# Eight experts with gated tokens, a reordered VectorE turn in block attention, and table maxima over ten turns

**Profiler page.** One profiled execution on the slowest core, in us unless ns is written; L12 is line 12 of the kernel. 1 busy time (PEld: TensorE's weight loads), 2 busy tenths in 40 slices (PEclk: granted clock), 3 DMA queues, 4 the chain that ended last, 5 costly groups with the idle time before them and its releaser, 6 DMA issues. The chain is left out here.

```text
span 5270.7 us, 139626 instructions
## 1 busy us (share of the span) xinstructions
PE 4525.9 (86%) x58178; PEld 1950.4 (37%) x58178; DVE 4245.9 (81%) x8678; ACT 2467.9 (47%) x2691; POOL 2037.1 (39%) x2342
## 2 busy tenths in 40 slices
PE   0006999999999999999999999999999987778888
PEld 0001344444433333333444444444444424433443
DVE  9997777877788888888777777778777717778988
ACT  0000455555555555555555555555555565541111
POOL 3206666666621111112666666666667002220000
PEclk9997899999999999999999999999999998879999
DMA  9901000000022222222000000000001010000000
GB/s 386 422 22 52 15 16 16 18 19 18 22 67 84 86 85 84 85 84 67 19 19 20 20 18 16 16 11 11 11 13 24 6 56 24 2 2 14 16 16 18
DMA packets 156202, 263.83 MB, mean 50 GB/s; under 512 B 77176, under 2 KB 103680, under 8 KB 142848
## 3 DMA queue, kind: packets, MB, share of 16 engines
q1 hardware_dynamic: 70912, 118.52, 6.7%
q0 software_dynamic: 74224, 69.66, 5.3%
q10 hardware_dynamic: 10512, 67.44, 3.1%
HBM read 144.87 MB, written 85.26 MB: 44 GB/s over the span
## 5 line engine op out<-in xcount | busy, mean ns | idle before, releaser
L373 DVE TENSOR_REDUCE mx<-M 128x1 f32<-128x512 f32 x4096 | 2701.9, 687 | 627.5 <-PE M L86 600.5
L244 ACT ACTIVATE probs<-S 128x1024 f32<-128x1024 f32 x2048 | 2097.9, 1024 | 1660.5 <-PE S L86 1648.6
L86 PE MATMUL M<-k_stack,q_stack 96*32 96x512 f16 x16384 | 1746.5, 387 | 54.5 <-DVE mx L373 34.9
L86 PE MATMUL S<-q_stack,k_stack 97*32 97x512 f16 x16384 | 1310.5, 379 | 8.2 <-PEq L1681 6.9
L1064 POOL DMA_INDIRECT gval<-in_edge_values,gidx x1024 | 971.1, 948 | 342.7 <-issue 342.7
L304 PE MATMUL O<-probs,v 128*32 128x512 f32 x8192 | 1090.1, 593 | 0.6 <-ACT o_sums L232 0.3
L315 PE MATMUL O<-probs,ones 128*32 128x512 f32 x8192 | 1090.0, 592 | 0.0
L86 PEld LDWEIGHTS M<-k_stack,q_stack 96*32 96x32 f16 x16384 | 507.9, 94 | 1013.4 <-DVE mx L373 635.6
L86 PEld LDWEIGHTS S<-q_stack,k_stack 97*32 97x32 f16 x16384 | 514.0, 97 | 818.1 <-issue 575.7
L838 POOL DMA_INDIRECT slot_table<-ev,idx x640 | 625.0, 977 | 240.5 <-issue 240.5
L634 PE MATMUL M<-mv,gmat 128*128 128x8 f32 x2 | 0.6, 356 | 406.6 <-DVE mv L611 406.6
(11 more groups left out here) (186 smaller groups left out, 3060.8 us busy)
## 6 DMA issues: line engine op xcount, KB each, us to landing
slot_table<-edge_zero ACTq DMA_DIRECT2D x64, 1024.0 KB, 20.2
edge_rc<-in_edges SPq DMA_DIRECT2D x32, 1024.0 KB, 10.3
list<-slot_table POOLq DMA_DIRECT2D x128, 256.0 KB, 3.3
slots<-slot_table POOLq DMA_DIRECT2D x128, 256.0 KB, 3.3
gval<-in_edge_values,gidx POOLq DMA_INDIRECT x1024
x_norm<-in_x SPq DMA_DIRECT2D x62, 256.0 KB
k_stack<-stage SPq DMA_DIRECT2D x384, 32.0 KB
q_stack<-stage SPq DMA_DIRECT2D x384, 32.0 KB
```

What stands on the lines that cost most here:

```text
L86: last = pe.matmul(out[r:r + D, :], stationary[:, r:r + D], moving, **flags)
L244: act.activation(t["probs"][:, (g * self.STEPS + s) % PROBS, :], t["S"][:, s % 2, :], ACT.Exp, scale=SCALE) \
L373: dve.reduce_max(t["mx8"][:, block % 2, row, kc:kc + 1], bank, AX.X).then_inc(self.m_taken, 1)
```

**Old kernel.**

| what | value |
|---|---|
| median of 3 runs | 5269.86 us (5267.77 to 5274.21) |
| profiled execution, its own time | 5272.55 us |
| profiled execution, its span | 5270.7 us |
| PE busy | 4525.9 us (86%) |
| DVE busy | 4245.9 us (81%) |
| ACT busy | 2467.9 us (47%) |
| POOL busy | 2037.1 us (39%) |
| mean granted TensorE clock | 0.971 |

**Task.**

```python
x = _L0_conv_ref(...)                      # 4 heads, 4096 x 4096 scores per image and head
t = _to_tokens(x)
t = t + _L1_attn_ref(_ln_t(t), ...)        # blocks of 32 tokens and their mean, edge bias, gate
t = t + _L1_ffn_ref(_ln_t(t), ...)
...
# attention of layer 1, for every block
scores = where(mask == 0, -1e9, q @ k * scale + w_bias)
combined = softmax(scores) + where(mask == 0, 0, w_bias * gate_w + gate_b)
out = (combined @ v) @ proj_w + proj_b
...
# experts of layer 1, for every token
router_probs = softmax(x @ router_w + router_b)
top_p, top_i = top_k(router_probs, 2)
top_p = top_p / sum(top_p)
expert_out = einsum('bnd,edc->bnec', x, expert_w) + expert_b
out = einsum('bnk,bnkc->bnc', top_p, take_along_axis(expert_out, top_i))
```

**Patch.** It has three parts.

- Experts: the expert product is taken over 512 tokens at once, `ew[x]` stationary and the tokens moving, with the tokens multiplied by their gate first. PE spreads a gate over 128 partitions with an fp16 product of `pick` and the gates, which are split into a high and a low fp16 part; DVE multiplies the tokens by it; PE adds the eight products up in one PSUM bank together with the bias. The gates of the two best experts come from `match_replace` in place of indices, and the softmax's own sum is left out, as the two best are divided by their sum. The gates are turned over with `transpose`. The layer norm's last product moves from DVE to GpSimd, and the loops are unrolled.
- Block attention: DVE's `weights` is split into `normalised_weights` and `mixed_weights`, `shifted_scores` into `read_scores` and `shift_scores`, and the four are interleaved.
- Layer 0: the 256 pieces of the table are taken beside ten turns (8 to 17) instead of eight, and the gather runs beside turns 18 to 31.

Of the experts stage the diff shows the lines that are new; those that they replace stand in the kernel above.

```diff
@@ TableMaxima @@
     TS, BUFS = 4, 4
     PIECES = SLOTS // 128 // TS
-    EACH = PIECES // NCH
-    def __init__(self, nc, ctx, t, table):
-        assert not (self.EACH % self.BUFS or self.PIECES % NCH)
-        self.t, self.table = t, table
+    def __init__(self, nc, ctx, t, table, turns):
+        assert not self.PIECES % self.BUFS
+        self.t, self.table, self.steps = t, table, turns * Attention.STEPS
...
     def dve(self, dve, turn, s):
-        steps = 2 * KT
-        for n in range(turn * self.EACH + s * self.EACH // steps, turn * self.EACH + (s + 1) * self.EACH // steps):
+        at = turn * Attention.STEPS + s
+        for n in range(self.PIECES * at // self.steps, self.PIECES * (at + 1) // self.steps):
             k = n % self.BUFS
@@ block_attention, DVE @@
-        def shifted_scores(s):
+        def read_scores(s):
             small = sm[:, s % 2, :, :]
-            c3 = sc[:, s % 2, :, :, :].rearrange("p k h c -> p (k h) c")
             s4 = sbk.rearrange("p (k h c) -> p k h c", k=QT, h=HEADS)
             at = s % GPI * QT
             dve.wait_ge(s_ready, s + 1)
...
                                                 ALU.mult, ALU.add)
             score.inc(last)
             dve.tensor_reduce(small[:, 0, :], sbk.rearrange("p (t c) -> p t c", c=BS), AX.X, ALU.add).then_inc(s_taken, 1)
+        def shift_scores(s):
+            small = sm[:, s % 2, :, :]
+            c3 = sc[:, s % 2, :, :, :].rearrange("p k h c -> p (k h) c")
             dve.wait_ge(s_taken, s + 1)
             score.sync()
             score.inc(dve.tensor_scalar(small[:, 0, :], small[:, 0, :], SCALE / BS, 1.0, ALU.mult, ALU.add))
...
             score.sync()
             score.inc(dve.tensor_tensor(small[:, 1, :], small[:, 1, :], small[:, 0, :], ALU.max))
             score.sync()
-            score.inc(dve.tensor_tensor(c3, c3, wide(small[:, 1, :]), ALU.subtract))
-            score.sync()
-            dve.tensor_tensor(small[:, 2, :], small[:, 0, :], small[:, 1, :], ALU.subtract).then_inc(shifted, 1)
-        def weights(e):
+            score.inc(dve.tensor_tensor(small[:, 2, :], small[:, 0, :], small[:, 1, :], ALU.subtract))
+            dve.tensor_tensor(c3, c3, wide(small[:, 1, :]), ALU.subtract).then_inc(shifted, 1)
+        def normalised_weights(e):
             small = sm[:, e % 2, :, :]
             c3 = sc[:, e % 2, :, :, :].rearrange("p k h c -> p (k h) c")
-            m3 = mix[:, :].rearrange("p (t c) -> p t c", c=BS)
             dve.wait_ge(exped, e * 2 + 2)
             mixing.inc(dve.tensor_reduce(small[:, 3, :], c3, AX.X, ALU.add))
             mixing.sync()
...
             mixing.sync()
             dve.scalar_tensor_tensor(small[:, 5, :], small[:, 2, :], 1.0 / BS, small[:, 4, :], ALU.mult, ALU.mult) \
                .then_inc(node, 1)
-            mixing.inc(dve.tensor_tensor(m3, c3, wide(small[:, 4, :]), ALU.mult))
+            mixing.inc(dve.tensor_tensor(mix[:, :].rearrange("p (t c) -> p t c", c=BS), c3, wide(small[:, 4, :]), ALU.mult))
+        def mixed_weights(e):
+            m3 = mix[:, :].rearrange("p (t c) -> p t c", c=BS)
             dve.wait_ge(spread, e + 1)
             mixing.sync()
             mixing.inc(dve.tensor_tensor(m3, m3, share[:, :, :], ALU.add))
...
             if g == 0:
                 ln.dve_center(dve, 0, 0)
             if live(e):
-                weights(e)
+                normalised_weights(e)
             if live(s):
-                shifted_scores(s)
+                read_scores(s)
+            if live(e):
+                mixed_weights(e)
+            if live(s):
+                shift_scores(s)
             if live(f):
                 dve.wait_ge(v_ready, f + 1)
@@ experts, names and tensors @@
+    LOW = 32
+    ROWS = LOW + EXPERTS
+    G_SCALE = 4096.0
+    PLACES = 4
     lg = sb("lg", [128, QT, EXPERTS])
+    rest = sb("rest", [128, QT, EXPERTS])
     mx, den = sb("mx", [128, QT]), sb("den", [128, QT])
     best = sb("best", [128, QT, 8])
-    bidx, bidxf = sb("bidx", [128, QT, 8], U32), sb("bidxf", [128, QT, 8])
-    gates = sb("gates", [128, 2, QT, EXPERTS])
-    g2 = sb("g2", [128, QT, EXPERTS])
-    acc = sb("acc", [128, 2, QT, C])
-    gt = sb("gt", [EXPERTS, CH])
+    gates = sb("gates", [128, QT, ROWS])
+    gt = sb("gt", [EXPERTS, 2, CH])
+    parts = sb("gate_parts", [128, 2, CH], F16)
+    pick = sb("pick", [128, EXPERTS, C], F16)
+    pick_one = sb("pick_one", [ROWS, EXPERTS])
+    gx = sb("gated_x", [128, PLACES, CH])
+    xh3 = sb("xh", [128, 3, CH])
     y = sb("y", [128, 2, CH])
     gate_scratch = sb("gate", [128, 1])
-    rbk, gtb, fbk = t["M"][:, 1, :], t["O"][:, 0, :], t["O"][:, 1, :]
-    ebk = t["S"]
+    rbk, gtb, yb = t["M"][:, 1, :], t["O"][:, 0, :], t["O"][:, 1, :]
+    wide_banks = t["S"][:, :, :].rearrange("p a (b n) -> p (a b) n", b=2)
@@ experts, PE, new lines @@
+        def spread_gate(m, x):
+            n = m * EXPERTS + x
+            if n >= PLACES:
+                pe.wait_ge(scaled, n - PLACES + 1)
+            pe.matmul(wide_banks[:, x % PLACES, :], pick[:, x, :], parts[:, m % 2, :], start=True, stop=True) \
+              .then_inc(wide_ready, 1)
+        ln.pe_mean(pe, 0)
...
+            if live(m):
+                pe.wait_ge(summed, m)
+                pe.wait_ge(gt_taken, m + 1)
+                pe.matmul(yb, t["eb"][:, :], gt[:, m % 2, :], start=True, stop=False)
+                for x in range(EXPERTS):
+                    n = m * EXPERTS + x
+                    pe.wait_ge(scaled, n + 1)
+                    last = pe.matmul(yb, t["ew"][:, x, :], gx[:, n % PLACES, :], start=False, stop=(x == EXPERTS - 1))
+                    last.then_inc(multiplied, 1)
+                    if x + PLACES < EXPERTS:
+                        spread_gate(m, x + PLACES)
+                    if x == 0 and live(g):
+                        ln.pe_var(pe, g)
+                    if x == 4 and live(f):
+                        pe.wait_ge(gated, f + 1)
+                        for k in range(QT):
+                            last = pe.transpose(gtb[0:ROWS, k * 128:(k + 1) * 128], gates[:, k, :], t["ident"][:, :])
+                        last.then_inc(gt_ready, 1)
+                    if x == 5 and live(g + 1):
+                        ln.pe_mean(pe, g + 1)
...
+                pe.wait_ge(split, f + 1)
+                if f == 0:
+                    pe.wait_ge(made, 3)
+                for x in range(PLACES):
+                    spread_gate(f, x)
@@ experts, ACT @@
+                act.activation(parts[0:ROWS, f % 2, :], gtb[0:ROWS, :], ACT.Identity, scale=G_SCALE).then_inc(high, 1)
+                act.activation(gt[:, f % 2, :], gtb[0:EXPERTS, :], ACT.Identity).then_inc(gt_taken, 1)
@@ experts, DVE and GpSimd, new lines @@
+        def scale_tokens(m, x):
+            n = m * EXPERTS + x
+            dve.wait_ge(wide_ready, n + 1)
+            if n >= PLACES:
+                dve.wait_ge(multiplied, n - PLACES + 1)
+            dve.tensor_tensor(gx[:, n % PLACES, :], xh3[:, m % 3, :], wide_banks[:, x % PLACES, :], ALU.mult) \
+               .then_inc(scaled, 1)
+        def shifted_logits(f):
+            dve.wait_ge(r_ready, f + 1)
+            dve.tensor_tensor(lg[:, :, :], rbk[:, 0:QT * EXPERTS].rearrange("p (t e) -> p t e", t=QT),
+                              t["rb"][:, :, :], ALU.add).then_inc(r_taken, 1)
+            dve.wait_ge(r_taken, f + 1)
+            own.inc(dve.tensor_reduce(mx[:, :], lg[:, :, :], AX.X, ALU.max))
+            own.sync()
+            dve.tensor_tensor(lg[:, :, :], lg[:, :, :], wide(mx[:, :]), ALU.subtract).then_inc(shifted, 1)
+        def two_best(f):
+            dve.wait_ge(exped, f + 1)
+            for k in range(QT):
+                last = dve.max(best[:, k, :], lg[:, k, :])
+            own.inc(last)
+            own.sync_apart(gate_scratch[:, 0:1])
+            own.inc(dve.tensor_tensor(den[:, :], best[:, :, 0], best[:, :, 1], ALU.add))
+            own.inc(dve.memset(best[:, :, 2:8], -1.0))
+            own.sync_apart(gate_scratch[:, 0:1])
+            for k in range(QT):
+                last = dve.match_replace(rest[:, k, :], best[:, k, :], lg[:, k, :], 0.0)
+            own.inc(last)
+            own.inc(dve.reciprocal(den[:, :], den[:, :]))
+            own.sync_apart(gate_scratch[:, 0:1])
+            own.inc(dve.tensor_tensor(rest[:, :, :], lg[:, :, :], rest[:, :, :], ALU.subtract))
+            own.sync()
+            dve.wait_ge(gt_ready, f)
+            own.inc(dve.tensor_tensor(gates[:, :, 0:EXPERTS], rest[:, :, :], wide(den[:, :]), ALU.mult))
+            dve.tensor_tensor(gates[:, :, LOW:ROWS], rest[:, :, :], wide(den[:, :]), ALU.mult).then_inc(gated, 1)
+        def low_parts(f):
+            low = slice(LOW, ROWS)
+            dve.wait_ge(high, f + 1)
+            dve.wait_ge(gt_taken, f + 1)
+            dve.scalar_tensor_tensor(parts[low, f % 2, :], gtb[low, :], G_SCALE, parts[low, f % 2, :],
+                                     ALU.mult, ALU.subtract).then_inc(split, 1)
```

(115 more changed lines are left out.)

74 lines of the change are left out of this document (3 added, 71 removed).

**Predicted.** Each of three stages had its own limit: attention a loop of DVE, TensorE and ScalarE, the experts TensorE after the change. 8 + 40 + 45, about 93 us off 5270, less some 5 us of set-up, gave 5180 us, range 5125 to 5235.

**After the run.** New time over old: 0.9766, so faster.

The kernel after takes 5146.3 us (median of 4 runs, 5143.1 to 5156.2) against 5271.4 us (4 runs, 5267.8 to 5274.2). The ratio is 0.9766, 95% interval 0.9749 to 0.9783: 125 us, or 2.3%, less.

A forecast was written before the change was run, and what follows sets the result against it.

The forecast's parts named there:

- 5 us of set-up: Whole kernel: some 5 us of set-up to be subtracted from the gain of about 93 us.
- the attention term: Block attention: 1.2 us less a group from about 12.3 us, 40 us in all over 32 groups.
- Experts, by terms: Experts stage: a group falls from 15.7 to 14.2 us, 45 us off, with TensorE taking over as the limit.
- the routing would still stall PE: Experts: routing on DVE still stalls TensorE, so a group takes 14.2 us against about 13 us of TensorE work.
- DVE's share would fall to 11.5 us: Experts: gated products go from 10.9 to 5.5 us a group, routing to some 3 us; DVE to about 11.5 us.
- The fp16 spreads: Experts: eight fp16 spreads of gates added on TensorE, estimated at half an f32 pass, 0.22 us.
- The named 0.94 us: Block attention: DVE's wait of 0.94 us a group for GpSimd's share is hidden by reading the scores in that gap.
- PE's weighted sum would start sooner: Block attention: reading the scores earlier frees TensorE's bank, so the weighted sum starts sooner; no separate size given.
- The next step: Block attention: DVE's waits for mean and projection shrink too, within the 1.2 us a group; no separate size given.
- Table maxima: Layer 0's table turns: 35 us of slowdown over eight turns; spreading the 256 maxima over ten gives 8 us back.
- The later gather: End of layer 0: the gather starts two turns, some 235 us, later and just fits GpSimd's idle 244.8 us.
- The feared case: Experts at 17.5 us a group over four buffers, gather overrunning 20 us, attention giving only 20 us: 5325 us; slower 0.05.

**Why the prediction came true, and where its terms were off.**

The forecast was 5180 us, 93 us less from three stages and 5 us of set-up, with a range from 5125 to 5235. Measured were 5146.3 us: the right direction and inside the range, 34 us lower than the likeliest value. All three stages gave more than forecast, so no error covered another in the sum; inside the attention term one did, as told below.

**The main cause.** Most of the gain, 67 of 124 us, is in the experts stage, where a group of 512 tokens went from 16.02 to 13.85 us. It took two things together: gated tokens (the tokens are multiplied by their gate first, so that TensorE, PE, adds the experts' products up by itself) and a short routing (the search for the two best experts on VectorE, DVE, without indices and comparisons). With the short routing alone, on the old products, the kernel took 5276.9 us against 5274.5 and a group 16.11 us; with gated tokens and the old routing a group took 16.77 us and the kernel 5245.5 us, 99 us more than with both (95 us by the ratios to the kernel before). Both together: 13.85 us. The reason is in the order of the work. Before, the two engines formed one loop: PE turned over the gates, made products and turned over the sums while DVE did the routing (about 6.1 us from the start of the turned gates to `y`), and then PE's remaining products had to go at the speed of DVE's sums (about 9 us). Taking DVE's work out of the first part only made it wait 2.7 us a group for PE. Gated tokens remove the long second part and let PE add up by itself, but they put the routing in the way of the fourth product: with the long routing PE waited 2.04 us there, and the loss ate the gain. 1.10 us of that delay was not the routing's own: in every group one comparison was held from 0.28 to 1.38 us beside GpSimd's product for the norm, which the same change had moved there. Without it the group would be some 15.7 us, an estimate that no run tested.

**Experts, by terms.** Forecast were 45 us. The new group was put at 14.2 us and came to 13.85 (11 us over the stage). The old one was read as 500 us over 32 groups, 15.7 us (the quotient is 15.6), but that window began when the first group was nearly finished; by the writes of the results it was 16.02 us (10 us over the stage). That PE would become the limit came true: 93% busy, with PE's work per group forecast at 13 us and measured at 326.1 us of 350, or 12.9 us. That the routing would still stall PE did not: PE's one wait of 0.94 us a group lies behind the low halves of the gates, which DVE can take only after ScalarE, ACT (DVE waits there for 3.9 us). That DVE's share would fall to 11.5 us was too cautious (224.9 us of 350, or 8.9 us a group); neighbouring operations overlap, which a sum of durations misses: 14 products of 0.34 us took 3.70 us in all. The fp16 spreads were estimated at 0.22 us each and start at such distances (four in 1.03 us). The set-up of 5 us came to 1 us: from the end of attention to the first result it was 31.9 us before and 32.7 after. Moving the norm's product to GpSimd gave nothing here: with it back on DVE the kernel took 5144.9 us.

**Attention.** Forecast were 1.2 us a group and 40 us in all, from a group of 12.3 us; measured were 1.50 us and 45.7 us, from 11.78 to 10.28 us. The order of the four parts of DVE's work did it: alone, it took 48.6 us off the kernel. The named 0.94 us of waiting for GpSimd's share vanished, as forecast. That PE's weighted sum would start sooner came true as well: PE's wait before it fell from 46.2 us, for DVE's reading of the scores, to 21.0 us, for DVE's transpose: from 1.8 to 0.8 us a group. DVE's own waits for PE, first in the kernel before, 4400 to 4700 us, then in the kernel after, 4390 to 4650 us:

```profile
DVE ln_xc L1141 <- PE M L1136: 29.0, 18, 2.7
...
DVE x_all L1367 <- PE S L1296: 15.8, 18, 1.2
```

```profile
DVE ln_xc L1141 <- PE M L1136: 39.1, 25, 3.0
DVE x_all L1375 <- PE S L1296: 9.5, 25, 1.0
```

The next step failed: it said that DVE's waits for the mean and the projection would shrink too. Only that for the projection did. Together they were 29.0 + 15.8 us before and 39.1 + 9.5 us after, 1.76 and 1.92 us a group when scaled by the group's length; PE now starts the mean late itself, waiting 23.2 us for ACT where it had waited 6.2. In their place came 0.72 us that the forecast did not see: DVE's busy time in a group fell from 8.80 to 8.08 us with nearly the same operations. 0.66 us of it is a hold: three of DVE's operations on SBUF, the on-chip memory, at times started while GpSimd multiplied, and took 555, 367 and 772 ns on average in place of 175, 175 and 684. Of 75 of them 17 started so, and these 17 were the long ones. So -0.94 - 0.72 + 0.16 = -1.50 us, and that the term came out near its forecast is in part luck: the hold that nobody had priced more than made up for the waits that didn't shrink. With only the last two subtractions exchanged and the wait between them dropped, the same 0.66 us went from the trace, with the GpSimd wait untouched, and the kernel was 12 us faster in the median; the new order alone removed both. An added GpSimd operation made a hold of its own, of another kind of operation (a scale and an offset of 16 elements, 132 to 418 ns). That the hold is worth its whole 0.66 us a group rests on the sum over the traces, as the added 0.29 us sat in front of a wait and cost nothing that could be measured.

The page "SBUF — State Buffer" of the Trainium skill, in "Who interferes with whom", says that DVE and GpSimd share a pair of SBUF ports which one instruction holds to its end, that a DVE instruction with two SBUF inputs contends with a GpSimd instruction that reads SBUF, and that `tensor_reduce` never does. By that rule the traces agree: the subtraction of 16 elements ended 0.03 us after GpSimd's product, and the reductions, at 672 to 682 ns, were the same in all of them.

**Table maxima.** In layer 0 the maxima of a table's 256 pieces were spread over ten turns instead of eight. Forecast were 8 us, measured 11.2. The eight turns of the kernel before, and the ten of the kernel after:

```profile
1495.00:2460.00 965.00, 920.58 (x12590) 334.42 (x12586) 846.69 (x1364) 536.41 (x537) 137.37 (x256) 1.00 0.30 86
```

```profile
1495.00:2682.00 1187.00, 1149.02 (x15730) 423.66 (x15729) 1029.87 (x1642) 669.62 (x671) 136.92 (x256) 1.00 0.26 74
```

PE issued 12590 instructions in 965 us of the eight table turns (13.05 per us), 15730 in 1187 us of the ten (13.25 per us), and 1357 in 100 us of later turns (13.57 per us), so the slowdown summed to about 37 us before and 28 us after. The later gather fitted, with 12.5 us to spare. No run had this part alone, but all eight traces agree: layer 0 ends at 4328.5 to 4331.3 us in the four with eight table turns, and at 4316.5 to 4319.1 us in the four with ten.

**The other side.** The feared case had PE and DVE alternate over four buffers at 17.5 us a group. It did not happen with this routing. With the old one the group was 16.8 us, near the feared size for another reason: DVE's work between the third and the fourth scaling was too long, not the buffers too few.

**What to carry to other kernels.**

A busy share of 91% does not make an engine the limit: look for what its next operation waits on once its own work is shorter. Here 59 us of DVE's work per 400 us came off and nothing was gained, until the loop between the two engines was cut as well. When a change has two halves, ask what each does alone: the short routing alone was worth nothing (5276.9 us against 5274.5), and the gated tokens without it, with the norm on GpSimd, made their stage longer (561.2 us against 532.0).

The page "Perfetto Trace Analysis" of the Trainium skill, in "Identifying the Most-Contended Engine", advises optimizing the engine with the highest occupancy, its share of busy time, first. In the experts stage that was DVE (91%, PE 84%), and the run that only shortened DVE's routing did not gain (ratio 1.0006), so here the measurement goes against taking the rule alone.

Where DVE and GpSimd both work on SBUF, compare the mean duration of DVE's smallest operations with their best: 555 ns against 175 ns for 16 elements was a hold that no wait in the profile names, and a changed order removed it. A hold can also sit where it counts: in the kernel with gated tokens and the old routing one of 1.10 us lay in the work ahead of the product that PE waited for.

**What the runs showed of the hardware.**

- A DVE operation on SBUF that starts during GpSimd's can last until GpSimd's ends: 1.12 us in place of 0.17 for 128x16 elements. One that started 0.08 us before GpSimd's did so too: 1.38 us in place of 0.28 for 128x8, in an operation that compares and multiplies by two scalars. It depends on the operation: a transpose wholly beside GpSimd's addition kept its 0.71 us. DVE operations that read PSUM nearly kept their time beside GpSimd (four of them at 282 ns each, and 269 ns without it).
- The reverse holds too: GpSimd's 128x512 product for the norm took 1.56 us where DVE's subtraction on SBUF had started 0.26 us before it, and 1.27 us otherwise.
- Where TensorE's waits were shorter its granted clock was higher, so a longer wait cost more than itself. In the attention the clock was 0.84 before and 0.93 after, and the pair of passes for the mean took 2.04 us in some groups and 1.02 to 1.10 us in others, the two levels of 1.2 and 2.4 GHz. With the old routing in the new experts stage PE waited 2.04 us, its next two passes took 1.98 us in place of 1.02, and it was busy 13.8 us a group (328.8 of 400 us, 16.77 us a group) where the kernel after needs 12.9 us, with a granted clock of 0.96 against 1.00.
- `match_replace` costs DVE about the same as finding indices (151 ns beside 160 ns for 128x8); what the new routing saves is the softmax's sum before them and most of what came after, above all eight comparisons of 0.28 us.
